# A graph network and a mixture of experts on one core: residual stored early, experts' results added onto it by scatters

## The edit

In layer 2 each block of `xs` is stored to `out` as it stands, before the experts (`put_residual`). The scatter of a block's results goes to `out` and adds there. A row that only fills a block has a node number at or above 3125 and is dropped by the bound. A node's two results must not be added at the same time, so a block waits for the block two before it to have landed, and, where the expert changes, for the one just before it; the number to wait for is made on VectorE (`put_upto`) and read by GpSimd. The column of `rows_d` with the first choice, `y_d`, `ys` and the additions at the end are gone.

```diff
-    RW = D + 2
-    GT = 5
+    RW = D + 1
...
-        y_d = nc.dram_tensor("y_d", [2 * NP + BLOCKS * P, D], F32).ap()
...
+            def put_residual(b):
+                sp.wait_ge(x2_made, b + 1)
+                t0, n = b * BW, len(tiles_of(b))
+                if n == BW:
+                    sp.dma_start(out[t0 * P:(t0 + n) * P, :].rearrange("(t p) d -> p t d", p=P), xs[:, t0:t0 + n, :]).then_inc(out_put, 16)
+                else:
+                    sp.dma_start(out[t0 * P:N, :], xs[0:TAIL, t0, :]).then_inc(out_put, 16)
             for L in range(2):
                 for b in range(BLKS):
                     for q in range(QG):
                         load_group(L, b, q)
+                        if L == 1 and 1 <= b < BLKS - 1 and q == QG - 1:
+                            put_residual(b - 1)
...
             sp.wait_ge(ring_used, 2 * BLKS * QG)
+            for b in range(BLKS - 2, BLKS):
+                put_residual(b)
             sp.dma_start(we1[:, :, :, :].rearrange("p e k n -> p (e k) n"),
...
-            for u in range(UB):
-                sp.wait_ge(block_put[u], middle * 16 + 32)
-            for g, (t0, t1, n) in enumerate(parts_out):
-                for k in range(2):
-                    r0 = k * NP + t0 * P
-                    sp.dma_start(ys[0:n, k, t0:t1, :],
-                                 y_d[r0:r0 + (t1 - t0 - 1) * P + n, :].rearrange("(t p) d -> p t d", p=n)).then_inc(ys_in[g], 16)
-            for g, (t0, t1, n) in enumerate(parts_out):
-                sp.wait_ge(summed, g + 1)
-                sp.dma_start(out[t0 * P:(t1 - 1) * P + n, :].rearrange("(t p) d -> p t d", p=n),
-                             xs[0:n, t0:t1, :]).then_inc(out_put, 16)
-            sp.wait_ge(out_put, 16 * len(parts_out))
...
             middle = middle_turns(pool)
-            with pool.Fori(0, middle + 2) as n:
+            pool.wait_ge(out_put, 16 * BLKS)
+            def add_rows(u):
+                pool.nop(nofuse=True)
+                pool.indirect_dma_start(out[:, :], bass.IndirectOffsetOnAxis(dest_i[:, u:u + 1], 0), yb[:, u, :], None,
+                                        bounds_check=N - 1, oob_is_err=False,
+                                        compute_op=ALU.add).then_inc(block_put[u], 16)
+            def other_expert(i, u):
+                landed = pool.value_load(put_upto[0:1, ds(i, 1)], min_val=16, max_val=16 * BTURNS)
+                pool.wait_ge(block_put[(u - 1) % UB], landed)
+            for u in range(UB):
+                pool.wait_ge(by_out, u + 1)
+                if u == 2:
+                    pool.wait_ge(block_put[0], 16)
+                if u:
+                    other_expert(u, u)
+                add_rows(u)
+            with pool.Fori(1, middle + 2) as n:
                 for u in range(UB):
                     pool.wait_ge(by_out, n * UB + (u + 1))
-                    pool.nop(nofuse=True)
-                    pool.indirect_dma_start(y_d[:, :], bass.IndirectOffsetOnAxis(dest_i[:, u:u + 1], 0),
-                                            yb[:, u, :], None).then_inc(block_put[u], 16)
+                    pool.wait_ge(block_put[(u - 2) % UB], n * 16 + (16 if u == 2 else 0))
+                    other_expert(n * UB + u, u)
+                    add_rows(u)
+            for u in range(UB):
+                pool.wait_ge(block_put[u], middle * 16 + 32)
...
+            then(v.tensor_tensor(block_cmp[:, 0, 1:BLOCKS, 0], block_expert[:, 1:BLOCKS], block_expert[:, 0:BLOCKS - 1], ALU.not_equal))
+            then(v.scalar_tensor_tensor(out=block_cmp[:, 0, 1:BLOCKS, 1], in0=block_cmp[:, 0, 1:BLOCKS, 0], scalar=16.0,
+                                        in1=put_before[:, :, :].rearrange("p n u -> p (n u)")[:, 1:BLOCKS], op0=ALU.mult, op1=ALU.add))
+            v.tensor_scalar(put_upto[:, 1:BLOCKS], block_cmp[:, 0, 1:BLOCKS, 1], 16.0, None, ALU.max)
...
-                v.scalar_tensor_tensor(out=dest_i[:, u:u + 1], in0=dest[:, 0, ds(i, 1)], scalar=dest[:, 1, ds(i, 1)],
-                                       in1=dest[:, 2, ds(i, 1)], op0=ALU.add, op1=ALU.add)
+                v.tensor_copy(dest_i[:, u:u + 1], dest[:, ds(i, 1)])
...
-            for g, (t0, t1, n) in enumerate(parts_out):
-                v.wait_ge(ys_in[g], 32)
-                v.tensor_tensor(xs[0:n, t0:t1, :], xs[0:n, t0:t1, :], ys[0:n, 0, t0:t1, :], ALU.add).then_inc(first_added, 1)
-                v.wait_ge(first_added, g + 1)
-                v.tensor_tensor(xs[0:n, t0:t1, :], xs[0:n, t0:t1, :], ys[0:n, 1, t0:t1, :], ALU.add).then_inc(summed, 1)
```

More of the change, by code:

```diff
@@ L118, in gnn_moe_kernel @@
         block_expert_i = sb("block_expert_i", [P, BLOCKS], I32)
-        dest = sb("dest", [P, 3, BLOCKS])
+        dest = sb("dest", [P, BLOCKS])
         dest_i = sb("dest_i", [P, UB], I32)
+        put_before = sb("put_before", [P, BTURNS, UB])
+        put_upto = sb("put_upto", [P, BLOCKS], I32)
         XPO = DIRECT * 2 * H * 4
@@ L232, in gnn_moe_kernel @@
         assert o <= RING
-        ys = at(RING, "ys", [P, 2, TILES, D])
-        assert RING + 2 * TILES * D * 4 <= Z3 + 20544
         psum = ctx.enter_context(nc.psum_tensor("psum", [P, 8 * 512], F32))
@@ L265, in gnn_moe_kernel @@
         block_put = [S(f"block_put{u}") for u in range(UB)]
-        ys_in = [S(f"ys_in{g}") for g in range(len(range(0, FULL, GT)) + 1)]
-        first_added, summed, out_put = S("first_added"), S("summed"), S("out_put")
+        out_put = S("out_put")
         dve, act_s, pool_s = S("dve"), S("act_s"), S("pool_s")
-        parts_out = [(t0, min(t0 + GT, FULL), P) for t0 in range(0, FULL, GT)] + [(FULL, TILES, TAIL)]
         CP = [P] * (CB - 1) + [CLAST]
@@ L339, in _ @@
                     sp.dma_start(to, of).then_inc(weights_in, 16)
-            sp.wait_ge(consts, 18)
+            sp.wait_ge(consts, 19)
             sp.dma_start(rows_d[E * RB * P:(E * RB + 1) * P, :], fill[:, :]).then_inc(fill_put, 16)
@@ L444, in _ @@
             pool.iota(fill[:, D:D + 1], [[1, 1]], base=NP, channel_multiplier=1, **f32).then_inc(consts, 1)
-            pool.memset(fill[:, D + 1:D + 2], -1.0).then_inc(consts, 1)
-            pool.wait_ge(consts, 16)
+            pool.iota(put_before[:, :, 0:1], [[16, BTURNS], [0, 1]], base=-16, channel_multiplier=0, **f32).then_inc(consts, 1)
+            pool.iota(put_before[:, :, 1:UB], [[16, BTURNS], [0, UB - 1]], base=0, channel_multiplier=0, **f32).then_inc(consts, 1)
+            pool.wait_ge(consts, 17)
             pool.affine_select(out=ident[:, :], in_=ident[:, :], compare_op=ALU.not_equal, fill=1.0,
@@ L637, in _ @@
             HALVES = ((0, 512), (512, IPAD - 512))
-            pe.wait_ge(consts, 18)
+            pe.wait_ge(consts, 19)
             pe.wait_ge(spans_made, 1)
@@ L958, in onehot_group @@
                 ins.then_inc(onehots, 1)
-            v.wait_ge(consts, 19)
+            v.wait_ge(consts, 20)
             v.wait_ge(cols_read, 2)
@@ L1050, in pick_block @@
                 then(v.tensor_copy(top[:, ts, :], top_i[:, ts, :]))
-                v.tensor_copy(rows[:, b % 2, 0:n, D + 1:D + 2], top[:, ts, 0:1])
                 for k, pick in enumerate((first, second)):
@@ L1139, in prepare @@
                 v.wait_ge(block_in[u], m * 16 + (c // UB + 1) * 16)
[L1140 to L1144, removed]
+                v.tensor_copy(dest[:, ds(i, 1)], xb[:, u, D:D + 1]).then_inc(dest_made, 1)
                 e = v.value_load(block_expert_i[0:1, ds(i, 1)], min_val=0, max_val=E - 1)
```

## What the kernel has to compute

```python
x = x + gnn(layernorm(x), edges)          # two aggregations, four dense products
xf = layernorm(x)
gate_scores = xf @ Wg + bg                # Wg 256 x 8
_, idx = top_k(gate_scores, 2)
mask = one_hot(idx, 8).sum(axis=-2)       # 1 for each of the two chosen experts
h = gelu(einsum('td,edh->teh', xf, W1) + b1)   # 256 -> 512
y = einsum('teh,ehd->ted', h, W2) + b2         # 512 -> 256
out = x + einsum('ted,te->td', y, mask)
```

## Baseline

| | before |
|---|---|
| median of 3 executions | 1344.29 us |
| the profiled execution, its own time | 1342.33 us |
| its span in the profile | 1340.6 us |
| TensorE busy | 1134.3 us (85%) |
| VectorE busy | 486.0 us (36%) |
| ScalarE busy | 351.7 us (26%) |
| GpSimd busy | 159.2 us (12%) |
| scatters to `y_d`: number, busy on GpSimd | 54, 53.4 us |
| DRAM read, written | 120.80 MB, 64.64 MB |

### Its profile

How to read it: one execution, slowest core, us unless ns; L and a number is a source line. 1 busy time by engine, 2 the same in 40 slices (tenths; PEclk the granted TensorE clock), 3 DMA queues, 4 the chain that set the end, 5 groups by cost and what they waited for, 6 DMA issues and landing times.

```text
span 1340.6 us, 18878 instructions
## 1 busy us (share of the span) xinstructions
PE 1134.3 (85%) x5370; PEld 843.8 (63%) x5371; DVE 486.0 (36%) x1731; ACT 351.7 (26%) x669; POOL 159.2 (12%) x176
## 2 busy tenths in 40 slices
PE   3666656639999999999999999999999639999970
PEld 0333333317565565656587888888888629999970
DVE  7898898831010101010103222312130444444434
ACT  0777777730111111111110000001000014444430
POOL 2101100100000000000004020211202022222220
PEclk9887887769999999999999999999999859999995
DMA  7233433466232423522376342434421562222218
GB/s 211 98 147 147 196 159 134 196 264 220 93 118 91 145 79 118 181 80 95 136 285 224 103 165 79 150 130 138 149 89 62 194 190 71 71 71 71 71 51 283
DMA packets 77294, 186.07 MB, mean 139 GB/s; under 512 B 11934, under 2 KB 50791, under 8 KB 75585
## 3 DMA queue, kind: packets, MB, share of 16 engines
q1 hardware_dynamic: 69842, 166.16, 35.3%
q0 software_dynamic: 6960, 19.31, 4.2%
q10 hardware_dynamic: 447, 0.00, 0.0%
HBM read 120.80 MB, written 64.64 MB: 138 GB/s over the span
## 4 chain that ended last, share of the span: by engine, by line
PE 76%; DVE 9%; issue 5%; DMA 4%; ACT 3%; SPq 1%; DVEq 1%; POOL 1%; POOLq 0%; ACTq 0%
PE psum L688 33%; PE psum L825 7%; PE psum L836 7%; PE psum L717 6%; PE psum L707 6%; PE psum L670 5%; DVE pick_m L957 5%; PE psum L754 3%; PE psum L699 3%; PE psum L691 1%; ACT strip L541 1%; DMA ring<-a_d 1%; ACT psum L518 1%; SPq L415 1%; DVEq L957 1%
## 5 line engine op out<-in xcount | busy, mean ns | idle before, releaser
L688 PE MATMUL psum<-ring,gp 128*128 128x512 f32 (+1 forms) x1400 | 324.1, 382 | 2.4 <-DVE diag_lo L983 1.9
L688 PEld LDWEIGHTS psum<-ring,gp 128*128 128x128 f32 x1400 | 247.1, 188 | 49.6 <-issue 2.8
L670 PE MATMUL psum<-pick_m,pick_s 128*128 128x400 f16 x616 | 159.4, 416 | 95.8 <-DVE pick_m L957 47.6
L670 PEld LDWEIGHTS psum<-pick_m,pick_s 128*128 128x128 f16 x616 | 84.5, 138 | 170.1 <-issue 159.6
L688 PE MATMUL psum<-ring,xp 128*128 128x512 f32 (+1 forms) x700 | 174.4, 397 | 18.4 <-DVE diag_lo L983 18.4
L957 DVE TENSOR_SCALAR pick_m<-col_h,key 128x400 f16<-128x400 f16 x616 | 159.5, 330 | 0.0
L688 PEld LDWEIGHTS psum<-ring,xp 128*128 128x128 f32 x700 | 125.7, 190 | 52.6 <-issue 29.7
L825 PEld LDWEIGHTS psum<-xbT,w_now 128*128 128x128 f32 x864 | 106.4, 194 | 4.9 <-ACT xbT L607 2.2
L825 PE MATMUL psum<-xbT,w_now 128*128 128x128 f32 x864 | 107.1, 278 | 1.5 <-DVE w_now L1148 1.0
L980 DVE SCALAR_TENSOR_TENSOR diag_f<-ident,scale,ring 128x128 f32<-128x128 f32 x50 | 25.3, 506 | 222.8 <-DMA ring<-a_d 221.7
L836 PE MATMUL psum<-we,hbT 128*128 x432 | 102.1, 380 | 0.0
(11 more groups left out here) (176 smaller groups left out, 859.9 us busy)
## 6 DMA issues: line engine op xcount, KB each, us to landing
ring<-a_d SPq DMA_DIRECT2D x60, 1280.0 KB, 5.6
a_d<-strip SPq DMA_DIRECT2D x12, 3200.0 KB, 9.0
we<-in_L_ffn_W_dram SPq DMA_DIRECT2D x2, 4096.0 KB, 21.0
xb<-rows_d SPq DMA_DIRECT2D x54, 129.0 KB, 2.1
g_d<-g_st POOLq DMA_DIRECT2D x11, 512.0 KB, 3.2
ys<-y_d SPq DMA_DIRECT2D x8, 640.0 KB, 8.9
ring<-a_d SPq DMA_DIRECT2D x10, 320.0 KB, 3.3
xp_f<-in_x_dram SPq DMA_DIRECT2D x1, 3072.0 KB
```

The source lines that it names most:

```text
L670: pe.matmul(psum[:, ds(off, MC)], pick_s[:, h, :, k], pick_m[:, h, k, :], start=False, stop=False, skip_group_check=True).then_inc(items_d ...
L688: mm = pe.matmul(to[:, 0:w], of, moving, start=(s == 0 and k == 0), stop=last and not mine)
```

## On the chip

Change in run time: -1.5%.

The changed kernel takes 1322.43 us (median of 4 executions, 1321.84 to 1325.81) against 1344.17 us for the kernel before beside it; the ratio is 0.9845, with a 95% interval of 0.9827 to 0.9863. It is faster by 1.4 to 1.7%. Its profiled execution is the longest of the four: 1325.81 us, with a span of 1323.9 us. It lies 3.4 us above the median, so the two profiles, with spans of 1340.6 and 1323.9 us, show less than the whole gain. Their account is made stretch by stretch, and not by the difference of the spans.

The account below looks back on a forecast made before the run. The prediction took the expert loop as bound by TensorE. Removing the end saves 35.7 us, less 5, 1.5 and 0.3 us, so 28.9 us off 1344.3 us gives about 1315 us, range 1307 to 1338 us.

Parts of the forecast that it names:

- TensorE goes on setting the pace of the expert loop: Expert loop: TensorE, at 3.73 us a block for 54 blocks, was expected to remain the limit after the change.
- The doubt that two scatters might not fit into two blocks: Expert loop: sum to landing 7.6 us against 7.46 us for two blocks, part of it counted ahead of the wait.
- The strongest way to the other side: Expert loop: scatter some 9 us to landing, 4.5 us a block, 41 us lost, about 1357 us; slower overall given 0.13.
- The loop starts 5 us later: Ahead of the expert loop: weights wait on SyncE for the last residual block, and transfers behind them fill DMA; 5 us.
- The last scatter takes 1.5 us more: End of the loop: an accumulating scatter reads its target first, so the last one was given 1.5 us more.
- 0.3 us for the end: After the last scatter: 0.3 us allowed for reading the semaphore value and the end.

## Review

### Why the prediction was right, and where it was off

The forecast was 1315 us, with a range of 1307 to 1338 us; the kernel took 1322.4 us. The main cause of the gain is the end that is no longer there. With the reading back, the two additions and the store left out of the kernel before, it took 1312.4 us, 32.2 us less; the change removes all of that. It gives some 10 us back: 6.5 to 8 us because the experts' weights are issued later (49.9 us from layer 2's last group to the expert loop's first product, against 43.4 us in the kernel before without its end and 41.9 us in the whole one), and 3 us behind the last bias sum (10.9 us to the end instead of 7.8 us), where an adding scatter and its waits end later and GpSimd's closing DRAIN follows in full.

**TensorE goes on setting the pace of the expert loop: right.** From the first bias sum of the loop to the last it took 195.56 us before and 195.55 us after. The doubt that two scatters might not fit into two blocks (7.6 us from sum to landing against 7.46 us) rested on too long a time: an adding scatter started 1.8 us after its sum and landed 3.8 us after its start, 5.6 us together. The first scatters ran late (the second and third wait for the one before although the expert is the same, because the number waited for is kept at 16 or more, and four changes of expert lie in the first eleven blocks) and started up to 5.7 us after their bias sums; by the fourteenth they had caught up, and from then on a scatter started 1.5 to 2.3 us after its sum, at two changes of expert 2.6 and 2.8 us, and the very last one 3.2 us. TensorE never waited for any of them.

**The strongest way to the other side is real, but needs only one scatter under way.** The prediction's way to a slower kernel was a scatter of some 9 us from issue to landing, which would set the pace of the loop even with two under way. An adding scatter landed 3.8 us after its start. With adding scatters of their real length and one under way, the pace became 5.5 us a block and the kernel took 1415.6 us, 71 us slower than before the change. That two may be under way, with the wait for the one just before it only where the expert changes (7 times in 52 real blocks), is what keeps the change a gain.

**The loop starts 5 us later: right in kind, too small.** From the end of layer 2's last group to the loop's first product it took 41.9 us before and 49.9 us after (49.0 us in the execution with only the end's wait moved). With the last two residual stores moved behind the weights and the filling rows the stretch was 43.4 us and the kernel took 1318.6 us; with the wait alone and no stores it was 47.9 us. So the wait for the last residual block is most of it, 4.5 to 6 us (the kernel before without its end, in which nothing of this stretch differs, took 43.4 us, 1.5 us more than the kernel before); the 1 to 2 us for the stored bytes are not shown apart from that spread. What I had not followed through is that SyncE issues in order. The issue of the bias transfer behind the weights took 17.0 us (14.8 us before; why it takes so long isn't shown), the filling rows are issued only after it, and the loop's first load waits for them. Before, the row scatters had ended this stretch. In the changed kernel the last of them landed 5.2 us later against layer 2's last group than before, about the 5 us of the prediction; the filling rows landed another 2.9 us later and now end the stretch.

**The last scatter takes 1.5 us more: the size was met, by another way.** From the last bias sum to the last landing it took 4.4 us before and 5.9 us after. (The prediction's 6.1 us was taken from the sum before the last, which ends at 1298.77 us; the last ends at 1300.49 us.) The last two blocks hold no real row and land in 2.7 us. The time went into the order: the last real block starts a new expert and waits for the one before it, and the last scatter waits for that block to land. With scatters that don't add the stretch to the end was 1 us shorter.

**0.3 us for the end: this is the step that failed.** The prediction let the kernel end 0.3 us after the last scatter's landing. It ended 5.0 us after it. GpSimd closes with a DRAIN of 4.56 us. Before, it ran from 1302.4 to 1308.1 us, under 32 us of reading back and storing, and nobody waited for it; once the scatters are the last work, it is the end of the kernel. With the wait for the last landings on SyncE instead, the DRAIN began beside the last scatter, the kernel took 1320.2 us and ended 3.6 us after the landing, still with the DRAIN's end.

Together: 4.7 us too little for the end and 3 us too little for the start of the loop make 7.7 us by the two profiles, near the 7.4 us between 1315 and 1322.4 us. The range held because it was wide enough for both.

The Trainium skill bears on two of these. Its page VectorE: DVE Perf Modes, section "The DRAIN you can't avoid", puts the DRAINs that the start and the end of a kernel have on all five engines at a constant 12 ns or so. SyncE's closing DRAIN took 13 ns here, but GpSimd's took 4562 ns, ScalarE's 812 ns and TensorE's 1948 ns; if these are the DRAINs that the page means, which no run here shows, the measurement decides. Its page DMA: Bandwidth & Descriptors, section "Rules for kernel authors", says that an accumulating transfer reads its destination and writes it later with nothing held in between, and tells the author to wait for the earlier transfer's semaphore. That is why the wait at a change of expert exists. No run here shows an addition lost, since every kernel that adds kept that wait.

### What to carry to other kernels

When the last stage is taken away, what ran hidden beside it becomes the end: look at what each engine still does after its last useful instruction, the closing DRAIN of an engine that issues scatters above all. A store that is put into an issuing engine's program also puts its wait ahead of all that the engine issues later; put it behind what the next stage needs first (here the weights and the filling rows), which was worth 6.5 us of the way to the loop and 3.9 us between the medians. Scatters that must not overlap are free only as long as the time from one start to the next, made up of the way to the landing and of what follows until the next start, is shorter than the pace of the engine that feeds them: 5.5 us against 3.73 us cost 93 us, two under way cost nothing in the loop.

### What the runs showed of the hardware

- GpSimd's closing DRAIN took 4.56 us (4.65 us behind scatters that don't add) when it began after the last landing, and ended 4.57 to 4.65 us after GpSimd's last scatter instruction when it began beside it; the four other engines' took 0.01 to 1.95 us.
- A scatter of 128 rows of 1 KB that adds to DRAM occupied GpSimd 1.55 us and landed 3.8 us after its start; the plain one 0.96 to 0.98 us and 2.5 to 2.6 us. It used 144 packets instead of 48, in the same kernel with the adding left out 48 again. One whose rows are all dropped by the bound still occupied GpSimd 1.55 us and landed after 2.7 us.
- The releaser that the profile infers can be off by a whole round: with one scatter under way it named VectorE's sum, which had been done 12 us earlier, and with two under way it named the scatter just before, which nothing waited for. The distances between starts and landings showed which wait was real.
